# Moving one 16-tile round of a two-pass adjacency kernel behind two rounds of the last column block, with other round sizes and one add per round

**Profiler page.** How to read it: one execution, slowest core, us unless ns; L and a number is a source line. 1 busy time by engine, 2 the same in 40 slices (tenths; PEclk the granted TensorE clock), 3 DMA queues, 4 the chain that set the end, 5 groups by cost and what they waited for, 6 DMA issues and landing times.

```text
span 399.2 us, 13910 instructions
## 1 busy us (share of the span) xinstructions
PE 380.1 (95%) x6018; PEld 222.6 (56%) x6018; DVE 321.5 (81%) x395; ACT 271.9 (68%) x531; POOL 68.5 (17%) x128
## 2 busy tenths in 40 slices
PE   8987999999999999999999999999999999999970
PEld 6643456465456546545654654565466456558860
DVE  2699798797889869787986979798697969794774
ACT  2697994896868678497857849785686878400264
POOL 2000200300200300020030003003000300389465
PEclk9999999999999999999999999999999999999995
DMA  7999999894798789579778957987895798300012
GB/s 281 389 387 382 386 386 386 298 374 164 256 379 303 266 314 385 199 274 391 290 264 305 387 195 271 389 305 265 288 388 194 275 392 318 133 4 3 4 56 84
DMA packets 56849, 109.86 MB, mean 275 GB/s; under 512 B 3792, under 2 KB 4176, under 8 KB 56784
## 3 DMA queue, kind: packets, MB, share of 16 engines
q1 hardware_dynamic: 55920, 107.79, 74.7%
q10 hardware_dynamic: 864, 1.14, 0.8%
HBM read 107.60 MB, written 1.31 MB: 273 GB/s over the span
## 4 chain that ended last, share of the span: by engine, by line
PE 86%; SPq 8%; DMA 3%; issue 1%; ACT 1%; POOL 0%; DVE 0%; ACTq 0%; POOLq 0%
PE pair L1431 44%; PE pair L1411 39%; SPq L1008 6%; DMA pooled<-in_adj 3%; PE pair L1444 3%; SPq L999 1%; SPq L994 1%; ACT pooled L1167 0%; POOL pooled L1084 0%; ACT pooled L1160 0%; SPq L1000 0%; DVE pooled L1332 0%; DVE pooled L1340 0%; PE pair L1477 0%; ACTq L429 0%
## 5 line engine op out<-in xcount | busy, mean ns | idle before, releaser
L1122 ACT ACTIVATE scratch<-pooled 128x1024 bf16<-128x1024 f32 x200 | 210.1, 1051 | 38.1 <-DMA pooled<-in_adj 36.7
L1233 DVE STREAM_TRANSPOSE pooled<-pooled 128x1024 f32<-128x1024 f32 x200 | 229.6, 1207 | 7.9 <-ACT scratch L1122 7.9
L1411 PE MATMUL pair<-pooled,rows_in 128*64 128x256 f32 x1600 | 181.3, 381 | 4.9 <-DMA pooled<-in_adj 4.8
L1431 PE MATMUL pair<-pooled,col_sum 32*64 32x320 f32 (+4 forms) x4224 | 178.9, 486 | 2.2 <-issue 1.7
L1411 PEld LDWEIGHTS pair<-pooled,rows_in 128*64 128x64 f32 x1600 | 111.7, 137 | 76.1 <-issue 11.7
L1431 PEld LDWEIGHTS pair<-pooled,col_sum 32*64 32x64 f32 x4224 | 90.9, 132 | 83.3 <-issue 66.4
L1255 DVE TENSOR_TENSOR pooled<-pooled,pair 128x320 f32<-128x320 f32 (+4 forms) x120 | 58.4, 548 | 46.7 <-PE pair L1431 46.5
L1054 POOL COPY col_sum<-col_half 32x256 f32<-32x256 f32 x80 | 31.7, 396 | 313.0 <-DVE col_half L1242 310.1
L1131 ACT COPY col_sum<-col_half 32x256 f32<-32x256 f32 x80 | 32.2, 403 | 40.4 <-DVE col_half L1242 39.6
L1122 ACT ACTIVATION_READ_ACCUMULATOR scratch<-pooled 128x1 f32 x200 | 37.3, 187 | 0.0
L1152 ACT ACTIVATE pooled<-pair 128x512 f32<-128x512 f32 (+1 forms) x6 | 3.2, 526 | 31.3 <-PE pair L1444 31.3
(11 more groups left out here) (48 smaller groups left out, 61.5 us busy)
## 6 DMA issues: line engine op xcount, KB each, us to landing
pooled<-in_adj SPq DMA_DIRECT2D x200, 512.0 KB, 9.3
pooled<-in_x SPq DMA_DIRECT2D x5, 256.0 KB, 3.8
out<-pooled ACTq DMA_DIRECT2D x4, 256.0 KB, 3.0
pooled<-in_x SPq DMA_DIRECT2D x1, 768.0 KB, 5.1
pooled<-in_x SPq DMA_DIRECT2D x1, 512.0 KB, 3.6
out<-pooled SPq DMA_DIRECT2D x2, 128.0 KB, 3.0
pooled<-in_w_ui ACTq DMA_DIRECT2D x1, 64.0 KB, 3.2
beta_sb<-in_beta SPq DMA_DIRECT2D x1, 32.0 KB, 8.9
```

Of the source, the lines that this page charges most:

```text
L1122: nc.scalar.activation(scratch[v % 2][:, :], slots[slot_of(v)], ACT.Square, accum_out=square_sum[:, v:v + 1]).then_inc(unit_scanned, 1)
L1233: nc.vector.transpose(tiles, tiles).then_inc(unit_turned, 1)
L1411: mm = pe.matmul(block_bank(c)[half(h), 0:w // 2], rows_in[:, t, :], slots[slot_of(v)][:, at:at + w // 2], start=(t == 0), stop=(t == T - 1))
L1431: mm = pe.matmul(round_banks(g)[a][half(b % 2), 0:w].rearrange("p (t r) -> p t r", r=32), col_sum[c % 2][quadrant(a), b, :], to[quadrant(a ...
```

**Timings so far.**

| what | value |
|---|---|
| time, median of three runs | 399.99 us (399.45 to 401.32) |
| the profiled execution's own time | 400.99 us |
| its span in the trace | 399.2 us |
| granted TensorE clock | 0.989 |
| PE busy | 380.1 us (95%) |
| VectorE, ScalarE, GpSimd busy | 321.5, 271.9, 68.5 us |
| share of the chain that ended last, TensorE | 86% |

**Task.**

```python
u = par_u[0] * par_u[1] * (diag_u[:, None] * ego_u @ W_u) + ego_u      # first 2048 rows
i = par_i[0] * par_i[1] * (diag_i[:, None] * ego_i @ W_i) + ego_i      # other 3072 rows
e = jnp.concatenate([u, i], axis=0)
h = adj @ (adj.T @ e)
mu, var = jnp.mean(h, axis=-1, keepdims=True), jnp.var(h, axis=-1, keepdims=True)
out = (h - mu) * jax.lax.rsqrt(var + LN_EPS) * ln_gamma + ln_beta + res
x = _layernorm(x + out, axis=-1)
x = _layernorm(x + second_layer(x, adj), axis=-1)
```

**Patch.** The 16-tile round of block 8 (the last but one) goes behind the first two rounds of block 9. The last block's rounds are 12, 12, 8, 8 tiles in place of 8, 8, 8, 8, 4, 4. The norm groups are no longer the rounds: there are seven, of 6, 6, 4, 8, 8, 4, 4 tiles. Closed tiles all go to the lower four banks; of the rounds from there on only the first of block 9 uses the lower banks, and the others the upper ones. Each round is added by one operation over four banks instead of four, except the last, which is added in two halves. The groups 1 and 3 are scaled on ScalarE and the others on VectorE, where it was 0 to 3 and 4, 5; SyncE issues all stores. The flag is found and loaded by the engines midway instead of at their end. For groups 5 and 6 the scale and add of `y` is a fused operation per tile. A factor of two is put into gamma, beta and the epsilons, and GpSimd's doubling of x goes.

```diff
-    PARTS += [((0, 8), (8, 8), (16, 8), (24, 8), (32, 4), (36, 4))]
+    PARTS += [((0, 12), (12, 12), (24, 8), (32, 8))]
+    ORDER = [(c,) + part for c in range(NB - 1) for part in PARTS[c]]
+    LAST = len(ORDER) - 1
+    ORDER[LAST:LAST] = [(NB - 1,) + part for part in PARTS[NB - 1][:2]]
+    LATE = LAST + 2
+    ORDER += [(NB - 1,) + part for part in PARTS[NB - 1][2:]]
...
+    NORM_PARTS = ((0, 6), (6, 6), (12, 4), (16, 8), (24, 8), (32, 4), (36, 4))
+    BY_ACT, BY_DVE = (1, 3), (0, 2, 4, 5, 6)
+    SHORT = 5
...
             if c == NB - 1:
-                return banks_of_block(NB - 2) == (g == LAST)
-            return banks_of_block(c) == (g < ROUNDS_AT[c + 1] - 1)
+                return banks_of_block(NB - 2) == (g != LAST)
+            return banks_of_block(c) == (c == NB - 2 or g < ROUNDS_AT[c + 1] - 1)
...
+        def round_sums(g, first, nt):
+            at = 32 * (first - place_of_round(g)[1])
+            sums = quad[1 if upper_banks(g) else 0][:, :].rearrange("p (a n) -> p a n", a=QUADS)
+            return sums[:, :, at:at + 32 * nt].rearrange("p a (t r) -> p a t r", r=32)
...
# GpSimd
-                nc.gpsimd.tensor_tensor(xk, xk, xk, ALU.add).then_inc(x_steps, 1)
...
             root_c(0)
+            root_y(0)
+            survives = edges_may_survive(pool)
             root_c(1)
-            root_y(0)
             root_c(2)
             root_y(1)
+            root_y(2)
             root_c(3)
-            root_y(2)
             root_c(4)
+            root_y(3)
             root_c(5)
-            root_y(3)
+            root_c(6)
             root_y(4)
             root_y(5)
+            root_y(6)
...
# ScalarE
             square_c(0)
+            square_y(0)
+            survives = edges_may_survive(act)
             square_c(1)
-            square_y(0)
             square_c(2)
             square_y(1)
-            make_out(0)
+            square_y(2)
             square_c(3)
-            square_y(2)
+            square_c(4)
             make_out(1)
-            square_c(4)
+            square_y(3)
             square_c(5)
-            square_y(3)
-            make_out(2)
+            square_c(6)
             square_y(4)
             square_y(5)
+            square_y(6)
             make_out(3)
...
# VectorE
-                for a in range(QUADS):
-                    to = h_of(first, nt)[:, a, :, :]
-                    share = round_banks(g)[a][:, 0:32 * nt].rearrange("p (t r) -> p t r", r=32)
...
+                to, share = h_of(first, nt), round_sums(g, first, nt)
...
+                    nc.vector.tensor_tensor(to, to, share, ALU.add).then_inc(round_added, 1)
...
# VectorE, make_y
+                if k >= SHORT:
+                    for i in range(nt):
+                        t = tiles.start + i
+                        made = nc.vector.scalar_tensor_tensor(x_all[:, t, :], nat_of(k)[:, i, D:2 * D], rstd[:, t:t + 1],
+                                                              x_all[:, t, :], ALU.mult, ALU.add)
...
# VectorE, its order at the end, after
+            add_round(LAST + 1)
             dve.wait_ge(eps_put, 4)
             sum_c(0)
...
+            make_y(0)
+            sum_y(0)
+            survives = edges_may_survive(dve)
+            make_out(0)
+            add_round(LATE)
+            sum_c(1)
+            sum_c(2)
+            make_y(1)
+            make_y(2)
+            add_round(LATE + 1)
+            sum_y(1)
+            sum_y(2)
+            sum_c(3)
+            make_out(2)
+            sum_c(4)
+            make_y(3)
+            for k in (NORMS - 2, NORMS - 1):
+                add_tiles(NR - 1, *NORM_PARTS[k])
             sum_y(3)
             make_y(4)
+            sum_c(5)
+            sum_c(6)
+            sum_y(4)
             make_y(5)
-            sum_y(4)
+            make_y(6)
             sum_y(5)
+            sum_y(6)
+            make_out(4)
+            make_out(5)
+            make_out(6)
...
# TensorE
+                if k == 1:
+                    pe.wait_ge(max_found, 3)
+                if k >= 2:
+                    pe.wait_ge(t_made, k - 1)
...
                 multiply_round(ROUNDS_AT[c] + 1)
-                multiply_round(ROUNDS_AT[c] + 2)
+                if c < NB - 2:
+                    multiply_round(ROUNDS_AT[c] + 2)
             multiply_round(LAST)
             multiply_round(LAST + 1)
             close_tiles(0)
-            multiply_round(LAST + 2)
-            close_tiles(1)
-            multiply_round(LAST + 3)
-            close_tiles(2)
-            multiply_round(LAST + 4)
-            close_tiles(3)
-            multiply_round(LAST + 5)
-            close_tiles(4)
-            close_tiles(5)
             pe.wait_ge(max_found, 1)
             pe.matmul(max_bank()[0:1, 0:P], part_max[:, :], ident[:, :], start=True, stop=True).then_inc(max_found, 1)
+            multiply_round(LATE)
+            close_tiles(1)
+            close_tiles(2)
+            multiply_round(LATE + 1)
+            close_tiles(3)
+            close_tiles(4)
+            multiply_round(LATE + 2)
+            close_tiles(5)
+            close_tiles(6)
```

More of the change, by code:

```diff
@@ L47, in adjacency_layers_kernel @@
     PARTS = [((0, 10), (10, 14), (24, 16))] * (NB - 1)
-    PARTS += [((0, 8), (8, 8), (16, 8), (24, 8), (32, 4), (36, 4))]
-    ROUNDS_AT = [sum(len(parts) for parts in PARTS[:c]) for c in range(NB + 1)]
-    LAST = ROUNDS_AT[NB - 1]
-    NR = ROUNDS_AT[NB]
+    PARTS += [((0, 12), (12, 12), (24, 8), (32, 8))]
+    ORDER = [(c,) + part for c in range(NB - 1) for part in PARTS[c]]
+    ROUNDS_AT = [sum(len(parts) for parts in PARTS[:c]) for c in range(NB - 1)]
+    LAST = len(ORDER) - 1
+    ORDER[LAST:LAST] = [(NB - 1,) + part for part in PARTS[NB - 1][:2]]
+    LATE = LAST + 2
+    ORDER += [(NB - 1,) + part for part in PARTS[NB - 1][2:]]
+    NR = len(ORDER)
+    assert ORDER[LATE] == (NB - 2,) + PARTS[NB - 2][-1]
     AHEAD = 2
@@ L58, in adjacency_layers_kernel @@
     LGROUPS = T // GT
-    NORMS = len(PARTS[NB - 1])
-    BY_ACT = 4
+    NORM_PARTS = ((0, 6), (6, 6), (12, 4), (16, 8), (24, 8), (32, 4), (36, 4))
+    NORMS = len(NORM_PARTS)
+    BY_ACT, BY_DVE = (1, 3), (0, 2, 4, 5, 6)
+    SHORT = 5
     BOUND = 0.2
@@ L205, in adjacency_layers_kernel @@
         xw_all = cols
-        pair = [ctx.enter_context(nc.psum_tensor(f"pair{b}", [P, 2 * CH], f32)) for b in range(4)]
-        bank = [pair[b // 2][:, CH * (b % 2):CH * (b % 2) + CH] for b in range(8)]
+        quad = [ctx.enter_context(nc.psum_tensor(f"quad{b}", [P, 4 * CH], f32)) for b in range(2)]
+        pair = [quad[b // 2][:, 2 * CH * (b % 2):2 * CH * (b % 2) + 2 * CH] for b in range(4)]
+        bank = [quad[b // 4][:, CH * (b % 4):CH * (b % 4) + CH] for b in range(8)]
         sum_bank = [bank[5], bank[6]]
@@ L322, in place_of_round @@
         def place_of_round(g):
[L324 to L328, removed]
+            return ORDER[g]
         def units_of(c, first, nt):
@@ L380, in nat_of, with added_through @@
         def nat_of(k):
-            first = 4 if upper_banks(LAST) else 0
-            b = first + 2 * (k % 2) if k < NORMS - 1 else 4 - first
-            return pair[b // 2][:, :].rearrange("p (t d) -> p t d", d=2 * D)
+            return pair[(2 if upper_banks(LAST) else 0) + k % 2][:, :].rearrange("p (t d) -> p t d", d=2 * D)
         def max_bank():
-            return bank[(4 if upper_banks(LAST + 1) else 0) + 2]
+            return bank[(4 if upper_banks(LAST) else 0) + 3]
+        def round_sums(g, first, nt):
+            at = 32 * (first - place_of_round(g)[1])
+            sums = quad[1 if upper_banks(g) else 0][:, :].rearrange("p (a n) -> p a n", a=QUADS)
+            return sums[:, :, at:at + 32 * nt].rearrange("p a (t r) -> p a t r", r=32)
+        def added_through(k):
+            first, nt = NORM_PARTS[k]
+            g = rounds_through(NB - 1, first + nt - 1)
+            return g if g < NR else NR - 1 + sum(1 for f, _ in NORM_PARTS[:k + 1] if f >= place_of_round(NR - 1)[1])
         def turned_of(g):
@@ L420, in norm_tiles @@
         def norm_tiles(k):
-            first, nt = PARTS[NB - 1][k]
+            first, nt = NORM_PARTS[k]
             return slice(first, first + nt)
         def norm_size(k):
-            return PARTS[NB - 1][k][1]
+            return NORM_PARTS[k][1]
         def store_out(eng, k):
-            first, nt = PARTS[NB - 1][k]
+            first, nt = NORM_PARTS[k]
             eng.dma_start(tile_rows(out, first, nt), ln_o[k % 4][:, 0:nt, :]).then_inc(out_stored[k % 4], 16)
@@ L979, in message_pool @@
                 nc.gpsimd.tensor_scalar(y_eps[:, group_tiles(k)], y_var[:, group_tiles(k)], 1.0 / (1.0 + LN_EPS),
-                                        LN_EPS - LN_EPS * LN_EPS / (1.0 + LN_EPS), ALU.mult, ALU.add).then_inc(x1_steps, 1)
+                                        (LN_EPS - LN_EPS * LN_EPS / (1.0 + LN_EPS)) / 4, ALU.mult, ALU.add).then_inc(x1_steps, 1)
                 pool.wait_ge(x1_steps, 2 * k + 1)
```

(118 more changed lines are left out.)

**Outcome.** The kernel needs nearly the same time, 0.41% less.

The changed kernel takes 398.51 us (median of 20 runs, 397.48 to 399.86), the kernel before 400.25 us in as many (399.22 to 402.25). The ratio is 0.9959, 95% interval 0.9944 to 0.9974: 0.41% or about 1.7 us faster, a small gain that is clear of the noise. The time lies inside the predicted range, 0.4 us from the predicted 398.1 us, and the chance given to "within 0.5%" was the largest.

The account below looks back on a forecast made before the run. TensorE was taken to bound the kernel up to the last closed tiles. Rounds lose 3.1 us, waits return 0.3 and 0.8, so TensorE ends 2.0 us earlier; a 0.2 us longer tail leaves 1.8: 398.1 us, range 396.6 to 399.7.

Parts of the forecast that it names:

- within 0.5%: Whole kernel: a time within 0.5% of the kernel before, chance 0.49; faster by over 0.5% had 0.45, slower 0.06.
- what four-tile rounds cost: TensorE after the last unit: four-tile rounds take 2.3 us against 1.7; new sizes remove 1.4 us work and 1.67 us idle.
- the single adds in the blocks: Column blocks ahead of the tail: one add per round runs on a VectorE with idle time, so no gain.
- what the shared banks give back: Late rounds share the upper banks, so each waits for the add before it; 0.3 and 0.8 us show.
- The two waits that were named: TensorE: 0.3 us for the add behind the second 12-tile round, 0.8 us for the last round's half add before both closings.
- the tail: Norms after TensorE's end: GpSimd's powers still follow, ScalarE's scaling and store issue leave the path; counted 0.2 us longer.
- The rival that didn't come: Shared-bank and GpSimd waits add up, issue gap returns in 8-tile rounds: 400.8 us; slower by over 0.5% had chance 0.06.

**Why the prediction was right, and where its terms were off.**

**The main cause.** The kernel is faster because TensorE has fewer and longer rounds after the last unit: 31.16 us of them where there were 33.93 us. Most of the difference is two four-tile rounds with 4.62 us of work and 1.67 us of idling, in whose place stands one eight-tile round of 3.72 us. With the last two rounds of the kernel before merged into one of eight tiles, and nothing else of the change but that round's place among the closings, TensorE's last closing ended 43.18 us after the last unit's multiply, exactly as with the whole change (44.02 us before). The last scaling came 0.85 us sooner (49.87 us beside 50.72) and the ratio to the kernel before was 0.9978, with an interval (0.9952 to 1.0003) that just reaches 1; the whole change brings 1.51 us there and 0.9959. The remaining 0.66 us lie behind the last closing and come from the rest of the change taken together, which was not split further: the order of norms, rounds and stores.

**Right: what four-tile rounds cost.** The prediction took 3.1 us off the rounds, 1.4 us of work and 1.67 us of idling, and 2.8 us came off. It said that the idle 1.67 us in the middle of a four-tile round would not come back with longer rounds; the changed kernel has none, and issuing its last round as two of four tiles brought back 1.78 us and raised the time by 1.8 us. The work of that split round grew by only 0.5 us, where 2.3 us for each four tiles would make 0.9. Why TensorE idles there is open. A round of four tiles has 128 matmuls and 128 weight loads in 2.3 us, one of eight the same number in 3.7 us, and the rows call the time issue, not a wait for another engine. The Trainium skill, "Runtime: NRT & Kernel Launch", section "Instruction fetch mechanics", states that a sequencer fetches its instructions through a DMA queue of its own in blocks of 256 while it executes. A fetch that falls behind fits the traces. Both idle stretches stand at the same place in TensorE's instruction stream, behind 5823 and 5822 matmuls, 0.8 and 0.6 us after the start of a packet on the instruction queue, and an eight-tile round passed that place without a gap. The second four-tile round of the kernel before, 2.36 us elsewhere in the stream, had no idle stretch either. So the cost is not one of every four-tile round; that a late fetch is the cause is not shown.

**Right: the single adds in the blocks are worth nothing.** From 100 us on TensorE is busy there without a gap. With four adds per round put back everywhere the ratio was 0.9960 beside 0.9959; the intervals leave room for about 1 us either way. An add of 16 tiles was expected at 2.2 us in one piece; it took 2.29 us, beside 2.48 us for four pieces. The Trainium skill, "VectorE: DVE Perf Modes", section "The TRN2 errata", gives (N + 151)/0.96 ns for an fp32 `tensor_tensor` add, from which 2.29 us for 2048 elements and 1.76 us for 1536 are estimated; the trace agrees with 2.29 and 1.75 us. Four adds of 512 elements in a row took 2.48 us, 0.28 us less than four times the 0.69 us of an add of that size by itself.

**Mis-sized: what the shared banks give back.** The prediction gave back 1.1 us, 0.3 ahead of the 16-tile round and 0.8 ahead of the last closings, and had TensorE end 2.0 us earlier. It ended 0.84 us earlier, with about 1.9 us given back. The two waits that were named came out near their size (0.2 us, and 0.85 us for the add between the last round and the closing behind it). The one that was missed is the last closing's 0.73 us for the bank of tiles 24 to 31, which VectorE still reads; and the 16-tile round took 7.13 us, where 0.436 us a tile makes 6.98.

**Mis-sized the other way: the tail.** It was forecast 0.2 us longer behind the closings and came out 0.67 us shorter (6.03 us from the last closing to the last scaling beside 6.70). Before, ScalarE scaled eight tiles and issued a store between the last closings and the last squares, 1.91 + 0.34 us of the chain; those are gone from it, as the prediction said, but it counted the tail 0.2 us longer all the same. The span then ended 0.25 us sooner after the last scaling too (3.81 us beside 4.06), which is no more than this stretch differs from trace to trace (3.66 to 4.62 us).

**Why the two errors nearly cancel.** They are largely one error, the missed wait. With a free bank for the changed kernel's last closing, the closings end 42.21 us after the last unit's multiply, 1.81 us sooner than before the change, and the tail behind them is 6.81 us, 0.11 us longer. Those are nearly the prediction's two terms (2.0 us sooner, 0.2 us longer). Yet the last scaling came only 0.19 us sooner than with the wait, because from about 386 us on GpSimd's powers follow each other without a break and set the end. So the wait makes the closings 0.97 us later and the tail 0.78 us shorter, and costs the kernel 0.19 us. The prediction hung the tail on the end of the closings; that a wait which it missed there would cost so little was no part of it, and in this the total was lucky. The sum of -2.0, +0.2 and 0 us was forecast as -1.8 or -1.9 us, and the trace has -0.84, -0.67 and -0.25 us, that is -1.76 us. The total was right and its two larger terms were not.

**The rival that didn't come.** The prediction's way to a slower time, the issue gap back and the waits adding up to 400.8 us, did not come; the eight-tile rounds at the end show no gap. The place of the 16-tile round, for which the prediction gave no gain of its own, guards a loss: with it back ahead of the last block's rounds the kernel took 404.54 us (ratio 1.0091), and with VectorE's add moved earlier as well 401.57 us (ratio 1.0046), 3.5 us above the changed kernel. Under the moved round run the whole first and second norm of group 0; without it the last two closings wait 4.4 us in all for VectorE. That is shown for this order of norms only: the kernel before and its variant with merged rounds have the round in the old place too, with another order, and lose nothing like it. About 0.9 of the 3.5 us are a lower TensorE clock after those waits: its granted clock fell to 0.50, and a closing of four tiles took 2.05 us in place of 1.13.

**What to carry to other kernels.**

When work is cut into rounds to release a pipeline behind it, the finest cut is not free: measure the round as it gets short, for here half the tiles took 2.1 to 2.4 us where all of them took 3.7, and one such round had an idle 1.7 us in it. Separate the cut of the matmuls from the cut of the work behind them, and put a long independent round where the first groups of that work need covering. Once the engines behind are the ones without a gap, an earlier end of TensorE buys almost nothing (0.97 us gave 0.19), so compare traces at several marks and from a common start, not by one total.

**What the runs showed of the hardware that was not expected.**

- An idle stretch of 1.67 or 1.78 us put down to issue stood in four-tile rounds (matmuls of 128 columns) of two kernels, both times behind 5822 or 5823 matmuls counted from the start. Another four-tile round and an eight-tile round over the same place had none.
- TensorE's granted clock fell to 0.50 inside the tail, after 2.8 and 1.6 us of idling around a closing of 1.13 us; the next closing of the same size took 2.05 us. In the changed kernel the idle stretches there are 0.85 and 0.73 us, and the granted clock stays at 1.00 up to the last closing.
- The moment at which the last unit's multiply ends moved by 0.7 us (343.68, 343.76 and 344.40 us) between the traces of three kernels whose code is the same up to there, and by 2.0 us (342.99 to 345.02 us) over all of them, without following the number of adds: more than the whole effect that was to be explained.
